# One-hot expert rows written ahead of the weighing, and unit-table words read without range checks, in a vision tower with two expert layers

**Profiler page.** How to read it: one execution, slowest core, us unless ns; L and a number is a source line. 1 busy time by engine, 2 the same in 40 slices (tenths; PEclk the granted TensorE clock), 3 DMA queues, 4 the chain that set the end, 5 groups by cost and what they waited for, 6 DMA issues and landing times.

```text
span 537.7 us, 9987 instructions
## 1 busy us (share of the span) xinstructions
PE 401.9 (75%) x2844; PEld 260.7 (48%) x2844; DVE 196.1 (36%) x616; ACT 132.8 (25%) x300; POOL 105.8 (20%) x122
## 2 busy tenths in 40 slices
PE   6990884479997997998548787878777777878750
PEld 6660543146663744665315454545454545555430
DVE  2335374313323276556532323232323233232203
ACT  1250312024341152232103222222121222222210
POOL 4203000203321090000112222221212122222210
PEclk9996897559999796577759888899888889798895
DMA  7542001783842293001486245644447745555325
GB/s 262 142 104 46 1 0 41 221 208 106 230 130 67 65 251 57 1 2 38 108 213 188 67 118 147 161 119 137 136 128 184 209 119 150 155 150 159 103 82 134
DMA packets 63605, 66.42 MB, mean 124 GB/s; under 512 B 14586, under 2 KB 52737, under 8 KB 63580
## 3 DMA queue, kind: packets, MB, share of 16 engines
q1 hardware_dynamic: 35340, 38.88, 28.3%
q10 hardware_dynamic: 24688, 20.25, 13.2%
q0 software_dynamic: 3552, 6.98, 4.5%
HBM read 101.12 MB, written 8.37 MB: 204 GB/s over the span
## 4 chain that ended last, share of the span: by engine, by line
PE 54%; DMA 12%; DVE 11%; issue 10%; SPq 5%; DVEq 5%; ACT 2%; ACTq 0%; POOLq 0%
PE ps L1158 47%; DVEq L339 4%; PE ps L1405 2%; DMA early<-parts 2%; DMA vload<-values 2%; DMA kblk<-in_L_ffn_wi 2%; PE ps L1264 2%; PE ps L1385 1%; DMA decaytab<-powers 1%; DVE yw L1087 1%; DMA reltab<-early 1%; PE ps L1299 1%; DMA parts<-yw,into 1%; PE ps L1191 1%; DMA rel<-reltab 1%
## 5 line engine op out<-in xcount | busy, mean ns | idle before, releaser
L1158 PE MATMUL ps<-kblk,xgT 96*64 96x384 f32 (+1 forms) x576 | 130.1, 604 | 54.7 <-DVE xgT L1076 25.3
L1158 PEld LDWEIGHTS ps<-kblk,xgT 96*64 96x64 f32 (+1 forms) x576 | 49.0, 159 | 106.4 <-issue 100.8
L1158 PEld LDWEIGHTS ps<-w,hid 128*64 128x64 f32 x864 | 70.0, 144 | 22.5 <-issue 17.1
L1158 PE MATMUL ps<-w,hid 128*64 128x192 f32 x864 | 79.7, 334 | 1.2 <-DMA w<-in_L_ffn_wo 0.9
L711 ACT ACTIVATE act_rows<-ps 128x384 f32<-128x384 f32 x72 | 34.8, 491 | 152.7 <-PE ps L1158 146.5
L549 POOL DMA_INDIRECT parts<-yw,into x36 | 36.4, 1011 | 172.8 <-DVE yw L1087 172.8
L1059 DVE TENSOR_TENSOR sel<-pos,table 128x320 bf16 x80 | 35.9, 489 | 79.5 <-issue 79.4
L542 POOL DMA_INDIRECT xg<-rows,idx x38 | 37.1, 976 | 92.4 <-DVE idx L1066 89.9
L1158 PE MATMUL ps<-zero_bf 128*128 128x512 bf16 x167 | 40.5, 397 | 0.0
L1086 DVE CAST into<-hold 128x1 uint32<-128x1 f32 x36 | 5.5, 154 | 90.9 <-PE ps L1158 90.8
L705 ACT ACTIVATE xgT<-ps 96x256 f32<-96x256 f32 x36 | 13.7, 381 | 87.8 <-PE ps L1385 87.6
(11 more groups left out here) (182 smaller groups left out, 420.5 us busy)
## 6 DMA issues: line engine op xcount, KB each, us to landing
kblk<-in_L_ffn_W SPq DMA_DIRECT2D x56, 576.0 KB
w<-in_L_ffn_W ACTq DMA_DIRECT2D x52, 576.0 KB
kblk<-in_L_ffn_wi SPq DMA_DIRECT2D x16, 576.0 KB
w<-in_L_ffn_wo ACTq DMA_DIRECT2D x12, 576.0 KB
vload<-values SPq DMA_DIRECT2D x6, 432.0 KB
w<-in_L_ffn_wo SPq DMA_DIRECT2D x4, 576.0 KB
w<-in_L_ffn_W SPq DMA_DIRECT2D x4, 576.0 KB
reltab<-early ACTq DMA_DIRECT2D x5, 426.0 KB, 5.1
```

Source lines behind the costliest of these rows:

```text
L1158: return pe.matmul(o, a, b, start=start, stop=stop, skip_group_check=True)
```

**Starting point.**

| | before |
|---|---|
| median of 3 runs (lowest to highest) | 541.64 us (539.88 to 547.41) |
| the profiled execution: time, span | 539.51 us, 537.7 us |
| TensorE matmul busy, share of the span | 401.9 us, 75% |
| VectorE busy | 196.1 us, 36% |
| ScalarE busy | 132.8 us, 25% |
| chain that ended last: TensorE, DMA, VectorE, issue, VectorE's sequencer | 54%, 12%, 11%, 10%, 5% |
| mean granted TensorE clock (share of full speed) | 0.839 |

**Reference program.**

```python
comb = _combine_weights(xf, Wg, bg, Wge, bge)      # two-level top-k: 4 of 32 experts per token
h = jax.nn.gelu(jnp.einsum('nd,edm->nem', xf, W1) + b1, approximate=False)   # 192 -> 768
y = jnp.einsum('nem,emd->ned', h, W2) + b2                                   # 768 -> 192
out = jnp.einsum('ne,ned->nd', comb, y)
```

**Change tried.** The one-hot copies leave `tagged` and become a function of their own, `experts_of`, which reads the experts of a job into registers, waits until the earlier job in the same slot has been through `first`, writes the one-hot rows and increments `s_expert`. VectorE runs it ahead of the `weigh` that it used to follow; `tagged` gets the registers and keeps its two small copies. Apart from that the reads of the unit table (on VectorE, SyncE and ScalarE) and the assertion in `select` no longer check the range of a word at run time.

```diff
--- before.py
+++ after.py
@@ -61,6 +61,7 @@
 OUT_BANK = ((0, 1, 0, 1, 0), (7, 7, 7, 7, 6))
 KEY_BANK = (0, 6, 1, 7)
 NCHUNK = TOK // UNIT
+BOUNDED = "list_jobs sums one-hot rows and takes the minimum, so each word of the table is in its range"
 FEWEST_ROUNDS = tuple(-(-c * TOK // UNIT // 4) for c in (1, 4))
 MOST_ROUNDS = tuple(-(-(c * TOK // UNIT + e) // 4) for c, e in ((1, E[0]), (4, E[1])))
 LN_EPS = 1e-5
@@ -337,7 +338,8 @@
 
             at = bass.ds(i * (2 * STEP) + (STEP * s + word), n)
             return nc.values_load_multi_w_load_instructions(jobs[:].rearrange("p r s w -> p (r s w)")[0:1, at], engines=[engine],
-                                                            min_val=0, max_val=most, bass_reorder=False)[1]
+                                                            min_val=0, max_val=most, bass_reorder=False,
+                                                            skip_runtime_bounds_check_because=BOUNDED)[1]
 
         def job_units(engine, l, i, s):
 
@@ -1053,7 +1055,7 @@
 
                     e0, e1, c0, c1 = job_words(mybir.EngineType.DVE, l, i, s, EXPERT, 4, max(E[l] - 1, NCHUNK))
                     for u, e, c in ((0, e0, c0), (1, e1, c1)):
-                        c = nc.s_assert_within(c, 0, NCHUNK)
+                        c = nc.s_assert_within(c, 0, NCHUNK, skip_runtime_bounds_check_because=BOUNDED)
                         mine = pos[:, :, bass.ds(e, 1)].rearrange("p t e -> p (t e)")
                         slots = table[:, bass.ds(c * UNIT + WHERE["count"][0], UNIT)]
                         ins = dve.tensor_tensor(sel[:, s, :, UNIT * u:UNIT * u + UNIT], view(mine, [[32, NT], [0, UNIT]]),
@@ -1065,18 +1067,26 @@
                     dve.wait_ge(s_inf[l], j + 1)
                     dve.tensor_scalar(idx[:, s:s + 1], ps[:, 7, 8 * s:8 * s + 1], ps[:, 7, 8 * s + 1:8 * s + 2], None, ALU.add).then_inc(s_idx[l], 1)
 
-                def tagged(j, i, s, again=True):
+                def experts_of(j, i, s, again=True):
+
+                    experts = job_words(mybir.EngineType.DVE, l, i, s, EXPERT, 2, E[l] - 1)
+                    if l:
+                        if again:
+                            dve.wait_ge(s_hp[l], j * 2 - 2)
+                        for u, e in enumerate(experts):
+                            ins = dve.tensor_copy(xgT[CP:128, s, 1, UNIT * u:UNIT * u + UNIT],
+                                                  view(table[CP:128, bass.ds(e + (WHERE["ident"][0] + CP), 1)], [[0, UNIT]]))
+                        ins.then_inc(s_expert, 1)
+                    return experts
+
+                def tagged(j, i, s, experts, again=True):
 
                     dve.wait_ge(s_gat[l][s], i * 16 + 16)
                     if again:
                         dve.wait_ge(s_yw[l], j - 1)
-                    for u, e in enumerate(job_words(mybir.EngineType.DVE, l, i, s, EXPERT, 2, E[l] - 1)):
+                    for u, e in enumerate(experts):
                         mine = slice(UNIT * u, UNIT * u + UNIT)
-                        if l:
-                            ins = dve.tensor_copy(xgT[CP:128, s, 1, mine], view(table[CP:128, bass.ds(e + (WHERE["ident"][0] + CP), 1)], [[0, UNIT]]))
                         dve.tensor_copy(hold[mine, s, :], xg[l][s][mine, bass.ds(e * 2 + D, 2)])
-                    if l:
-                        ins.then_inc(s_expert, 1)
 
                 def weigh(j, i, s, again):
 
@@ -1101,26 +1111,30 @@
                         ins = dve.tensor_tensor(h[:, tiles[0]:tiles[-1] + 1, :], ps[:, 2 + b, 0:len(tiles) * D].rearrange("p (t n) -> p t n", n=D),
                                                 h[:, tiles[0]:tiles[-1] + 1, :], ALU.add)
                     ins.then_inc(s_hbo, 1)
-                tagged(0, 0, 0, False)
+                tagged(0, 0, 0, experts_of(0, 0, 0, False), False)
                 slots_of(2, 0)
-                tagged(1, 0, 1, False)
+                tagged(1, 0, 1, experts_of(1, 0, 1, False), False)
                 slots_of(3, 1)
                 select(2, 0)
+                experts = experts_of(2, 1, 0)
                 weigh(0, 0, 0, False)
-                tagged(2, 1, 0)
+                tagged(2, 1, 0, experts)
                 slots_of(4, 0)
                 select(2, 1)
                 with dve.Fori(0, more) as r:
+                    experts = experts_of(r * 2 + 3, r + 1, 1)
                     weigh(r * 2 + 1, r, 1, True)
-                    tagged(r * 2 + 3, r + 1, 1)
+                    tagged(r * 2 + 3, r + 1, 1, experts)
                     slots_of(r * 2 + 5, 1)
                     select(r + 3, 0)
+                    experts = experts_of(r * 2 + 4, r + 2, 0)
                     weigh(r * 2 + 2, r + 1, 0, True)
-                    tagged(r * 2 + 4, r + 2, 0)
+                    tagged(r * 2 + 4, r + 2, 0, experts)
                     slots_of(r * 2 + 6, 0)
                     select(r + 3, 1)
+                experts = experts_of(more * 2 + 3, more + 1, 1)
                 weigh(more * 2 + 1, more, 1, True)
-                tagged(more * 2 + 3, more + 1, 1)
+                tagged(more * 2 + 3, more + 1, 1, experts)
                 weigh(more * 2 + 2, more + 1, 0, True)
                 weigh(more * 2 + 3, more + 1, 1, True)
                 nk = CHOICES[l]
```

**Forecast.** TensorE sets the second expert layer's pace but waits for VectorE: 541.6 - 50.2 = 491.4 us. With a clock gain of up to 22 us set against returning waits for weights, the forecast was 489 us, range 472 to 508.

**Outcome.** Change in run time: -13.4%.

The kernel with the change takes 470.38 us (469.2 to 470.74, 4 runs) against 541.98 us (4 runs) before: a ratio of 0.866, 95% interval 0.860 to 0.873. It is 71.6 us faster, and the profiled execution's span fell from 537.7 to 468.7 us.

What follows compares the result with a forecast made beforehand.

Steps and rivals of the forecast that it cites:

- TensorE's gap, 50.2 us in 26 waits: Second expert layer, between jobs: TensorE waits for VectorE's weighing, reading and one-hot copies; the change removes 50.2 us.
- VectorE has time for the moved work while it waits for the second product: Second expert layer: VectorE waited 74.1 us in 27 waits, 2.7 us a job, so the moved work fits there.
- The clock, "22 us in all" if it stays up: Blocks of products alternating between 6.46 and 4.76 us: without gaps, 13 blocks could each lose 1.7 us.
- in the dense stretches some gaps should come back as waits for weights: Second expert layer: jobs under 7 us ask a faster weight stream, so some gaps return; no separate size given.
- a DMA share of 0.70 in a 40 us stretch: Share of the DMA engines already 0.70 in one stretch, 0.42 in another; cited for gaps returning as weight waits.
- The floor of 467.5 us from VectorE's cycle: Lower bound on the kernel's time with all VectorE waiting gone: 541.6 - 74.1 = 467.5 us.
- buy little: Fewer range checks shorten VectorE's cycle but, with the gap gone, gain little themselves; no size given.
- The first expert layer unchanged: The first expert layer has no one-hot rows and should stay as it is.

**Why the prediction was wrong.**

Main cause of the measured outcome: between two jobs of the second expert layer TensorE stood still for VectorE's reads, checks and one-hot copies, and behind more than half of these gaps its clock fell (14 blocks of 25 took 6.46 instead of 4.76 us). The change takes both away. The parts add up in the traces: filling the gap with products of zeros, without shortening it, made the jobs 23.8 us shorter (the clock; 522.58 us in all); leaving out the range checks alone, which also ended the long blocks, took 20.9 us from the gaps (495.37 us in all); moving the copies ahead of the weighing takes the remaining 29.3 us and gives back 3.7 us as a wait for weights and 1.4 us in the slow block behind it. 23.8 + 20.9 + 29.3 - 3.7 - 1.4 = 68.9 us, of the 70.5 us by which the jobs became shorter.

- That TensorE's gap, 50.2 us in 26 waits, comes from the weighing, the reading and the copies, and goes with the move: right. After the change no matmul of the jobs waits for VectorE.
- VectorE has time for the moved work while it waits for the second product: right, but with the checks left in it fits only just. In the full change VectorE still waits 66.6 us for second products; with the copies moved and the checks kept (479.78 us in all) 15.7 us of that wait are left, and VectorE paces some 12 jobs, by about 0.14 us each.
- The clock, "22 us in all" if it stays up: right in kind and size (23.8 us), but set down as a correction that something else would cancel.
- **The step that failed: "in the dense stretches some gaps should come back as waits for weights".** The forecast of 489 us leaves some 20 us for this above 541.6 - 50.2 - 22 = 469.4 us, though the trace before has no wait for weights among the jobs to size it by. Measured among the jobs: one wait of 3.7 us and 1.4 us for the slow block behind it. With half of each weight reload left out the jobs took 154.0 instead of 159.2 us and TensorE was busy all the time from 300 to 400 us, so the stream cost about 5 us and not 20. The time, 470.38 us, so lies 1.6 us below the range's lower end of 472.
- Why it was mis-sized: a DMA share of 0.70 in a 40 us stretch was read as near a limit. After the change the share is 0.86 at 235 GB/s in such a stretch, and the matmuls are busy 40.00 of 40 us. A share is no wait: in this kernel the weights of a slot (the buffers of every second job) are asked for when the slot's last product with the old ones has ended, and are needed only by that slot's next job, with the other slot's job in between. The one transfer that was late took 10.74 us: TensorE began to wait for it at 384.78 - 3.7 = 381.1 us, 7.1 us after its start at 374.00. Transfers that landed in that time cost nothing here, at a share of 0.86 too.
- The floor of 467.5 us from VectorE's cycle: it holds only with the checks in place. There a job that VectorE paced took 5.94 us, where 229.7 / 27 - 74.1 / 27 = 5.8 us was the implied one. Without the checks VectorE's own part of a job is about (159.2 - 66.6) / 27 = 3.4 us, and the jobs follow each other in TensorE's 5.80 us. That the measured time came near 467.5 us is a coincidence of the two.
- Fewer range checks "buy little" once the gap is gone: with the copies moved, keeping the checks cost 0.14 us in some 12 jobs and 4.1 us more of waits for weights by the trace, and some 6 us by the faster executions (a mean of 476.2 us from two that lie 6.2 us apart, against 470.17 us). What the forecast didn't say is how much leaving them out buys without the move: 47 us, because it shortens the gap by 0.8 us and that also keeps the clock up. By the medians the checks alone gain 47.2 us and the move alone 62.8 us, together 71.6 us: the clock can be won only once, and the gap too.
- The first expert layer unchanged: right. From its first to its last weighing it took 159.8 - 121.2 = 38.6 us and takes 160.6 - 122.6 = 38.0 us; the first weighing of the second layer came 2.1 us later, not earlier.

The Trainium skill, page "TensorE: Matmul & The Clock Gate", section "What's actually happening", says that the low rate is TensorE's default and that activity releases it. The traces fit this: the clock granted was 0.74 over a long block behind an idle gap, and 1.00 over a block once products of zeros stood in the gap. But behind 11 of the 25 bare gaps the block took 4.76 or 4.77 us all the same.

**What to carry to other kernels.**

Where the engine that sets the pace waits for a short chain on another engine, list that chain's register reads and checks too: they don't count as busy time, and here leaving out the checks of two words made a 1.9 us gap 0.8 us shorter. A short standstill of TensorE can cost about half as much again in the products behind it (here 24 us beside 50), so look for blocks of equal work with different times. Before setting a loss to DMA against a gain, compare each transfer's time with the time it has, not the share of busy DMA engines.

**What was unexpected of the hardware.**

Gaps of 1.1 us left the clock alone, and so did 1.9 us gaps with products of zeros in them (0.81 us of each on record), while bare gaps of 1.9 us took the clock down 14 times in 25. The long blocks mostly alternate with short ones (6.46, 4.76, 6.46, 4.76 us from 404 us on), but three times two long ones follow each other (6.45 and 6.46 us at 394.89 and 404.35 us, for one), so they don't belong to one of the two slots. The lower clock was not there during the gap: the rows show 1.00 in it and 0.63 in the first 4.3 us behind it (421.64 to 425.90 us). A fall shows behind a longer wait as well: 0.60 over the block that followed the 3.7 us wait for weights. The two stretches, of the kernel before and of the kernel after:

```profile
421.64:425.90 4.26, 4.26 (x18) 2.15 (x20) 1.22 (x4) 0.49 (x1) 0.97 (x1) 0.63 0.79 225
...
384.78:388.20 3.42, 3.42 (x24) 2.43 (x25) 0.00 (x0) 0.00 (x0) 0.00 (x0) 0.60 0.91 274
```
